# A transformer layer on eight cores: a new front order, the rotation on VectorE, norms through column strips, and the diagonal mask ahead of the splitting of the sum

## The edit

The front asks for the value weights only as the first tiles of x land, makes the statistics of the next tile before it normalises this one, lets the values lag three tiles instead of two, has eight value slots instead of four, and loads the tables of cosine and sine behind all of x. The rotation is two VectorE multiplications of 64 rows each, which read the other half of the rows, with the sign in the sine table. The squares behind the normalising are summed once for two units, in four matmuls of 32 columns that write four strips of 32 rows; the maxima of the strips go through memory to all rows at the end. In the attention the mask runs before the splitting of the sum.

```diff
                 for i in range(4):
+                    gpsimd.wait_ge(xL[i], 16)
                     load_wv(i)
                 for i in range(NSLOT):
-                    gpsimd.wait_ge(aX, (11, 12, 13, 14, 15, 16)[i])
+                    gpsimd.wait_ge(aX, (12, 13, 14, 15, 16, 16)[i])
                     load_piece(i)
...
                 load_x(1)
-                sync.wait_ge(wvL[1], 16)
                 load_x(2)
                 load_x(3)
                 sync.dma_start(out=cf[:, :], in_=cf_h.ap()).then_inc(iL, 16)
@@ -390,12 +400,11 @@
                     if t + 4 < NTT:
                         sync.wait_ge(aX, t + 1)
                         load_x(t + 4)
-                    if t + 4 == NTT:
-                        sync.dma_start(out=cosf[:, :], in_=cosf_h.ap()).then_inc(csL, 16)
-                        sync.dma_start(out=sinf[:, :], in_=sinf_h.ap()).then_inc(csL, 16)
-                    if t >= 4:
-                        store_v(t - 4)
-                for t in range(NTT - 4, NTT):
+                    if t >= 5:
+                        store_v(t - 5)
+                sync.dma_start(out=cosf[:, :], in_=cosf_h.ap()).then_inc(csL, 16)
+                sync.dma_start(out=sinf[:, :], in_=sinf_h.ap()).then_inc(csL, 16)
+                for t in range(NTT - 5, NTT):
                     store_v(t)
...
-                sync.wait_ge(bO, 64)
+                for l in range(4):
+                    sync.dma_start(out=_ap(mst_h, l * 20, [[20, 1], [1, 20]]),
+                                   in_=mst[32 * l:32 * l + 1, :]).then_inc(bO, 16)
+                sync.wait_ge(bO, 128)
+                sync.dma_start(out=mrb[:, :], in_=_ap(mst_h, 0, [[0, 128], [1, 80]])
+                               ).then_inc(bL, 16)
...
-                transposes(0)
-                transposes(1)
-                for t in range(2, NTT):
-                    value(t - 2)
+                for t in range(NTT):
+                    if t >= VLAG:
+                        value(t - VLAG)
                     transposes(t)
-                value(NTT - 2)
-                value(NTT - 1)
+                for t in range(NTT - VLAG, NTT):
+                    value(t)
...
-                def rot(v):
+                def norm_pair(w):
+                    tensor.wait_ge(uN, 2 * w + 2)
+                    if w >= 1:
+                        tensor.wait_ge(uX, w)
+                    else:
+                        tensor.wait_ge(vE, NTT)
+                    for c in range(4):
+                        mm = tensor.matmul(
+                            rps[32 * c:32 * c + 32, 0:512], onesm[:, 0:32],
+                            usq2[:, c * 512:(c + 1) * 512], start=True, stop=True)
+                    mm.then_inc(uNS, 1)
+
+                def norm_relation(v):
                     po = (v % 2) * 1024
-                    tensor.wait_ge(uH, v + 1)
-                    if v >= 1:
-                        tensor.wait_ge(uX, v)
+                    tensor.wait_ge(uSq, v + 1)
+                    tensor.wait_ge(uX, NPAIR + v - NQK)
                     for q in range(2):
                         mm = tensor.matmul(
-                            rps[:, q * 512:(q + 1) * 512], rtm,
-                            uhat[:, po + q * 512:po + (q + 1) * 512], start=True, stop=True)
-                    mm.then_inc(uR, 1)
...
-                        if ec == 2 and u >= 2:
-                            nsum(u - 2)
+                        if ec == 2 and u % 2 == 1 and 3 <= u < NQK + 2:
+                            norm_pair((u - 3) // 2)
+                        if ec == 2 and u >= NQK + 2:
+                            norm_relation(u - 2)
                         if ec == 3 and 1 <= u <= NQK:
                             sums(u - 1)
-                        if ec == 13 and 1 <= u <= NQK:
-                            rot(u - 1)
...
+                    if t >= NVS:
+                        scalar.wait_ge(vS[t % NVS], 16 * (t // NVS))
+                    scalar.copy(value_slot(t), vps[:, (t % 2) * 512:(t % 2 + 1) * 512]).then_inc(vE, 1)
...
                     if u >= 2:
-                        scalar.wait_ge(uNS, u - 1)
+                        scalar.wait_ge(uNS, u // 2)
...
-                for t in range(NTT - 1):
-                    layer_norm(t + 1)
-                    if t + 2 < NTT:
-                        stats(t + 2)
+                for t in range(1, NTT):
+                    if t + 1 < NTT:
+                        stats(t + 1)
+                    layer_norm(t)
                 constants()
...
+                def pair_max(w):
+                    vector.wait_ge(uNS, w + 1)
+                    col = 16 + w if w < NKV else w - NKV
+                    vector.reduce_max(mst[:, col:col + 1], rps[:, 0:512], AX.X).then_inc(uX, 1)
...
+                    if u % 2 == 0 and 2 <= u <= NQK:
+                        pair_max(u // 2 - 1)
...
-                    vector.wait_ge(uR, u + 1)
-                    vector.tensor_tensor(ut1[:, :], rps[:, :],
-                                         sinf[:, hh * 1024:(hh + 1) * 1024],
-                                         ALU.mult).then_inc(uT, 1)
+                    vector.tensor_tensor(ut1[0:64, :], uhat[64:128, po:po + 1024],
+                                         sinf[64:128, hh * 1024:(hh + 1) * 1024], ALU.mult)
+                    vector.tensor_tensor(ut1[64:128, :], uhat[0:64, po:po + 1024],
+                                         sinf[0:64, hh * 1024:(hh + 1) * 1024], ALU.mult)
                     if u >= 4:
                         vector.wait_ge(uS[u % 4], 16 * (u // 4))
+                    if u < 2:
+                        for t in range(NTT - NVS + 4 + 2 * u, NTT - NVS + 6 + 2 * u):
+                            vector.wait_ge(vS[t % NVS], 16 * (NTT // NVS))
...
+                vector.wait_ge(bL, 32)
                 vector.tensor_tensor(
-                    kvm[:, :], _ap(kvmax2, 0, [[NKU, 128], [2, 4]]),
-                    _ap(kvmax2, 1, [[NKU, 128], [2, 4]]), ALU.max).then_inc(bD, 1)
+                    _ap(kv2, 0, [[8, 128], [4, 2], [1, 4]]),
+                    _ap(mrb, 16, [[80, 128], [40, 2], [1, 4]]),
+                    _ap(mrb, 36, [[80, 128], [40, 2], [1, 4]]), ALU.max)
+                vector.tensor_copy(_ap(maxq2, 0, [[64, 128], [4, 16], [1, 4]]),
+                                   _ap(mrb, 0, [[80, 128], [1, 16], [20, 4]]))
+                vector.drain()
+                vector.tensor_tensor(kvm[:, :], kv2[:, 0:4], kv2[:, 4:8],
+                                     ALU.max).then_inc(bD, 1)
...
-                            if g >= VSUM_G and i == g - 1:
-                                split_sum(p, h)
                             if i == g:
                                 po = (k % 3) * 2048
                                 for a in range(2):
@@ -1210,8 +1226,10 @@
                                                  [[3 * 2048, 128], [(512, 256)[a], 2], [1, 128]])
                                     vector.tensor_tensor(
                                         blocks, blocks,
-                                        _ap(cb, 4 * 128, [[5 * 128, 128], [0, 2], [1, 128]]),
+                                        _ap(cb, 3 * 128, [[4 * 128, 128], [0, 2], [1, 128]]),
                                         ALU.mult).then_inc(eTr, 1)
+                            if i == g and g >= VSUM_G:
+                                split_sum(p, h)
...
+    g["sinf"] = np.ascontiguousarray((np.sin(emb) * np.repeat([1.0, -1.0], 64)).T.astype(f32))
```

More of the change, by code:

```diff
@@ L39 @@
 NUNIT = NQK + 12
+NPAIR = NQK // 2
 NGO = 8
@@ L43 @@
 NOS = 8
+NVS = 8
+VLAG = 3
 NQUAD = 16 * (1 + 2 + 3 + 4)
@@ L118, in build_program @@
     downs_h = dram("downs_r", [1, E], F32)
-    cb_h = dram("cb", [128, 5 * 128], BF16)
+    cb_h = dram("cb", [128, 4 * 128], BF16)
     cosf_h = dram("cosf", [128, S], F32)
@@ L133, in build_program @@
     bst_h = dram("b_st", [4, 6], F32, "Internal")
+    mst_h = dram("m_st", [4, 20], F32, "Internal")
     with ExitStack() as L0:
@@ L137, in build_program @@
         sem = lambda n: L0.enter_context(nc.semaphore(n))
-        cb = sbuf("c_b", [128, 5 * 128], BF16)
-        ident, onesm, rtm, blkm, tri = (cb[:, i * 128:(i + 1) * 128] for i in range(5))
+        cb = sbuf("c_b", [128, 4 * 128], BF16)
+        ident, onesm, blkm, tri = (cb[:, i * 128:(i + 1) * 128] for i in range(4))
         cf = sbuf("c_f", [128, NCF], F32)
@@ L149, in build_program @@
         maxq2 = sbuf("st_maxq2", [128, 64], F32)
-        kvmax2 = sbuf("st_kvmax2", [128, NKU], F32)
+        mst = sbuf("st_m", [128, 20], F32)
+        mrb = sbuf("st_mrb", [128, 80], F32)
+        kv2 = sbuf("st_kv2", [128, 8], F32)
         kvm = sbuf("st_kvm", [128, 4], F32)
@@ L171, in build_program @@
         xnt = at("xnt", 120, [128, 2 * E], BF16)
-        vst = at("vst", 128, [128, 4 * 512], BF16)
+        vst = [at("vst0", 128, [128, 4 * 512], BF16), at("vst1", 192, [128, 4 * 512], BF16)]
```

(68 more changed lines are left out.)

## The computation

```python
xn = layernorm(x)
# attention: 16 query heads, 4 key/value heads, D = 128
q = rope(rms_norm(xn @ Wq.T)); k = rope(rms_norm(xn @ Wk.T)); v = xn @ Wv.T
# rope(t) = t * cos + concat(-t[64:], t[:64]) * sin
Rq, Rk = xn @ Wrq.T, xn @ Wrk.T               # 12 heads x 32
bias = (Rq @ Rk.T) * graph_scale              # heads 0-3 symmetrised, heads 12-15 without
attn = softmax(causal(q @ k.T / sqrt(D) + bias))
s = concat_heads(attn @ v) @ Wo.T
# feed-forward, 5632 wide
hdn = silu((xn @ gate_w.T) * gate_s) * ((xn @ up_w.T) * up_s)
g = silu((hdn @ down_w.T) * down_s)
y = x + s * g
```

## Where the time went without the edit

| | |
|---|---|
| time, median of 3 | 3051.54 us (2993.59 to 3208.64) |
| profiled execution, its own time | 2993.99 us |
| its span | 2992.1 us |
| TensorE busy | 2908.2 us (97%) |
| VectorE busy | 868.5 us (29%) |
| ScalarE busy | 733.4 us (25%) |
| transfers, first two of 40 slices | 86% or less and 63% or less busy, 238 and 145 GB/s |
| TensorE waiting in the value matmuls for ScalarE's copies | 16.0 us, the longest 11.1 us |
| TensorE waiting in the weighted values for VectorE's mask (L1211) | 10.3 us in 15 waits |

### Profiler output for the unedited kernel

How to read it: one execution, slowest core, us unless ns; L and a number is a source line. 1 busy time by engine, 2 the same in 40 slices (tenths; PEclk the granted TensorE clock), 3 DMA queues, 4 the chain that set the end, 5 groups by cost and what they waited for, 6 DMA issues and landing times.

```text
span 2992.1 us, 36417 instructions; the slowest of 8 cores (2988.5 to 2992.1 us)
## 1 busy us (share of the span) xinstructions
PE 2908.2 (97%) x14056; PEld 1315.0 (44%) x14056; DVE 868.5 (29%) x1034; ACT 733.4 (25%) x845; POOL 197.5 (7%) x378
## 2 busy tenths in 40 slices
PE   6899999999999999999999999999999989999999
PEld 3444444444444444444444444444444344443334
DVE  6477774101010010000101010010000124677774
ACT  3355551100000000000100000000000374666661
POOL 0000000000000000000000000000000000000000
PEclk9999999999999999999999999999999999999999
DMA  8632324555555544445544444446745418543327
GB/s 238 145 67 60 67 61 96 95 92 87 97 92 92 92 78 76 89 90 92 92 78 76 74 77 78 78 78 149 134 90 92 129 42 240 160 135 108 95 76 216
DMA packets 131599, 306.70 MB, mean 103 GB/s; under 512 B 21736, under 2 KB 62824, under 8 KB 128616
## 3 DMA queue, kind: packets, MB, share of 16 engines
q0 software_dynamic: 52064, 196.11, 35.9%
q1 hardware_dynamic: 66968, 99.35, 11.2%
q10 hardware_dynamic: 12400, 8.92, 1.1%
HBM read 424.90 MB, written 50.33 MB: 159 GB/s over the span
## 4 chain that ended last, share of the span: by engine, by line
PE 90%; DVE 3%; ACT 2%; DMA 2%; DVEq 2%; issue 2%; ACTq 1%; POOL 0%; SPq 0%; POOLq 0%
PE f_ps L620 41%; PE d_ps L648 20%; PE u_ps L588 12%; PE w_ps L759 4%; PE sc L690 3%; PE o_ps L717 2%; PE fin L759 2%; ACT pt L976 1%; PE sm_ps L734 1%; DVE acc L1153 1%; DMA sp_v<-vst 1%; PE u_rot L573 1%; DVE st_ln L1007 1%; DVEq L1010 1%; PE sc L675 1%
## 5 line engine op out<-in xcount | busy, mean ns | idle before, releaser
L620 PE MATMUL f_ps<-xn,ring 128*128 128x512 bf16 x5632 | 1216.2, 379 | 0.0
L620 PEld LDWEIGHTS f_ps<-xn,ring 128*128 128x128 bf16 x5632 | 551.1, 98 | 664.5
L648 PE MATMUL d_ps<-ring,hfm 128*128 128x512 bf16 x2816 | 608.1, 379 | 0.0
L1128 DVE SCALAR_TENSOR_TENSOR hfm<-f_ps,c_f,sg 128x1024 bf16<-128x1024 f32 x88 | 113.0, 1284 | 1085.2 <-PE f_ps L620 1083.3
L648 PEld LDWEIGHTS d_ps<-ring,hfm 128*128 128x128 bf16 x2816 | 275.5, 98 | 332.2
L588 PE MATMUL u_ps<-xn,ring 128*128 128x512 bf16 x1664 | 380.5, 379 | 0.0
L925 ACT ACTIVATE sg<-f_ps,c_f 128x1024 f32<-128x1024 f32 x88 | 97.9, 1113 | 1084.8 <-PE f_ps L620 1084.8
L976 ACT ACTIVATE pt<-sc,st_bneg 128x1024 bf16<-128x1024 f32 (+1 forms) x320 | 297.8, 981 | 191.7 <-PE sc L690 175.3
L588 PEld LDWEIGHTS u_ps<-xn,ring 128*128 128x128 bf16 x1664 | 162.8, 98 | 196.3
L1137 DVE TENSOR_TENSOR dtmp<-d_ps,downs_b 128x512 f32<-128x512 f32 x64 | 44.0, 691 | 562.9 <-PE d_ps L648 561.8
L759 PE MATMUL w_ps<-oring,ob 128*128 128x512 bf16 x768 | 186.9, 379 | 4.5 <-DVE ob L1179 4.2
(11 more groups left out here) (84 smaller groups left out, 1420.4 us busy)
## 6 DMA issues: line engine op xcount, KB each, us to landing
ring<-wg POOLq DMA_DIRECT2D x88, 512.0 KB, 5.1
ring<-wu POOLq DMA_DIRECT2D x88, 512.0 KB, 5.1
ring<-wd POOLq DMA_DIRECT2D x88, 512.0 KB, 5.1
oring<-sp_o POOLq DMA_DIRECT2D x64, 512.0 KB, 6.9
xt<-x SPq DMA_DIRECT2D x16, 1024.0 KB, 7.5
xw<-x SPq DMA_DIRECT2D x64, 256.0 KB, 4.9
y<-xw SPq DMA_DIRECT2D x64, 256.0 KB, 3.6
ring<-wq POOLq DMA_DIRECT2D x16, 512.0 KB, 6.2
```

What stands on the lines that cost most here:

```text
L620: mm = tensor.matmul(fps[:, po + q * 512:po + (q + 1) * 512], ring_ap(fb + 2 * ic + which, ec * 128, 128), xn[:, ec * S + half * 1024 + q ...
L648: mm = tensor.matmul(dps[:, t * 512:(t + 1) * 512], hfm[:, ic * 1024 + t * 128:ic * 1024 + (t + 1) * 128], ring_ap(pc, i * 512, 512), star ...
L1128: vector.scalar_tensor_tensor(hfm[:, ic * 1024:(ic + 1) * 1024], fps[:, p * 2048 + 1024:p * 2048 + 2048], ups_c[:, ic:ic + 1], sg[:, p * 1 ...
```

## Measured

The edit saved 1.2% of the run time.

The kernel takes 2959.28 us (median of four, 2958.27 to 2959.6). Against executions of before taken beside it the ratio is 0.9882, 95% interval 0.9858 to 0.9906: 1.2% faster, within 2%.

The account below looks back on a forecast made before the run. The prediction took TensorE to set the end, as long as VectorE keeps up. From 2994 us it took 26 for the units, 19 for the front and 5 for the attention, giving 2944 us, range 2922 to 2978.

Parts of the forecast that it names:

- Units: Unit stage: removing rotation matmuls (17 us) and running norm matmuls as side-by-side strips (9 us) gains 26 us together.
- 9 us for the strips: Unit stage: 80 norm matmuls of 32 columns, four per pair of units, partly overlap in the array, gaining 9 us.
- VectorE as the pace of the units: Unit stage: at 9.5 us a unit instead of 8.2, 40 units lose 52 us; kernel about 3022 us; slower given 0.03.
- Front: Value stage before the units: eight slots, stores ahead of the tables and VectorE's new order together gain 19 us.
- VectorE's new order: Front: hides VectorE's 12.9 us of waiting for the inverse deviation, of which perhaps 4 us is left as gain.
- Attention: Attention stage: the mask ahead of the splitting can end waits summing to 10.3 us; 5 us counted as gained.
- Bounds: Feed-forward: the longer round trip of the bounds ends before the third product needs its buffer; no time charged.
- the other two terms: The gains forecast outside the attention: 26 us in the units and 19 us in the front.

## Review

### Why the prediction was right and where it was wrong

The main cause of the measured outcome: the units lost 25.8 us and the front 17.2 us, 43 us together, and the attention gave 8.5 us of that back, 6 to 7 us of it through the new order of mask and splitting. The kernel before with that order alone took 3000.96 us instead of 2994. The kernel after with the old order put back took 2952.45 and 2953.39 us instead of 2959.28, and with the splitting moved once more, behind the read of the projection's bank, it took 2942.86 us.

- **Units: right.** The prediction took 26 us from the removed rotation matmuls and from summing the squares in strips of 32 columns that run side by side, on the ground that TensorE never waits in that stage. Measured: a pair of units takes 15.12 us instead of 16.40, over 20 pairs 25.6 us. Four strips take 0.40 us, one matmul 0.38. The prediction's 9 us for the strips also fit: a group takes 0.42 us of TensorE's stream where four full matmuls took 4 x 0.216, which is 8.9 us over 20 groups.
- **VectorE as the pace of the units, the named danger: it did not come.** The strongest way to a slower kernel was VectorE needing 9.5 us for a unit. Its extra pass of 1.22 us a unit fits; it still waits 0.9 us for ScalarE in each query unit, where it waited 2.0, and a unit takes 15.12 / 2 = 7.56 us.
- **Front: the size nearly right, the reason half wrong.** 19 us were forecast and 17.2 came. The prediction gave most of it to eight value slots and to stores ahead of the tables of cosine and sine. With four slots instead of eight the kernel took 2958.43 us, the same; with four slots and the tables asked for early again it took 2970.52 us. So the place of the tables in the queue is the larger part, about 12 us as long as there are four slots. VectorE's new order is worth 3 to 5 us, for which 4 were forecast. What the later value weights and the lag of three tiles are worth alone was not run. (The transfers, which the prediction has at 86% busy in the first slice, were at 81% by the trace.)
- **Attention: wrong, and this is the step that failed.** The prediction read 10.3 us of TensorE waiting for the mask and counted 5 us of it as gained, because the mask ahead of the splitting can end waits; the price of a later splitting it put at nothing. The waits for the mask did all end, but the prediction asked only who waits for the mask, and not what VectorE has to do next. Behind mask and splitting VectorE reads the single PSUM bank of the output projection. Before, the splitting ran while ScalarE was still making the weights of the diagonal block, and the read began 1.29 us after the projection on average; now the splitting starts only behind the mask, the read begins 1.96 us after the projection, and TensorE waits 16.3 us for that bank in 27 waits. Two things made the exchange a bad one: the waits for the mask were in the last group of queries alone, so in the third group there was nothing to gain and 6.2 us to lose; and the splitting, which nobody needs before the second block of the next head, still stood ahead of something that is needed at once. With the splitting behind the read as well, both waits are gone and the read begins 0.18 us after the projection. About 2 us of the longer attention did not go when the old order was put back; their cause stays open.
- **Bounds: right.** The prediction held that the longer way of the maxima through memory ends in time. It did not reach TensorE; the feed-forward takes 1824.3 us before and after.
- **The sum.** It stood on the 2994 us of the profiled execution: 50 us were forecast and 35 came, so the time lies inside the range, and the gain is 15 us short. The attention is 13.5 us of that (5 forecast, -8.5 measured), the front 1.8. That the time still fell near the forecast is due to the other two terms, not to this one.

### What to carry to other kernels

Before an operation is moved on an engine that works in order, list everything behind it and ask for each who waits for it. Ask also whether the operation filled time in which its engine had to wait anyway. Moving the mask forward was right; it paid only once the splitting, the one operation with time to spare, had gone behind everything that another engine waits for. The same holds for a transfer queue: a large load that is needed late belongs behind the small stores that free buffers; here four buffers then did as well as eight.

### What was not expected of the hardware

- Four matmuls of 128x32 weights over 512 columns took 0.40 us together, hardly more than the 0.38 us of one full matmul. In the stream the group costs about two matmuls (0.42 us against 0.216 for one), because 0.21 us more than in an unbroken stream pass around it.
- A store of 128 KB that stood behind 2 MB of loads in its queue was on the chain of before for 29.46 us.
